# Mixed tiles written to DRAM and read back scattered, in place of an on-chip scatter for each tile

## The diff under test

For feature tiles 0 to 55 of each half, SyncE stores the whole mixed tile (128 partitions x 1 KB) to a scratch tensor `dz` in DRAM with one DMA, and the buffer is free when that store has landed. Once tile 55 of a half is stored (two tiles later in the sequence, at places 110 and 115 of 128), ScalarE issues four DMAs that read the 56 tiles back into 112 partitions of `zmix`, 16 KB for each partition and DMA. `mix64` waits for the load of its quarter. Tiles 56 to 63 of each half are still scattered on chip. The wait for the spill of the normalised input (`x2_out[1]`), whose memory `zmix` of half 1 reuses, moves from the first scatter of half 1 to the load.

```diff
+THROUGH = 56
+LOAD_AT = {UP_AT[(THROUGH - 1, h)] + 2: h for h in range(2)}
+
+def stored_before(i, parity):
+    return sum(1 for k in range(parity, i, 2) if UP_SEQ[k][0] < THROUGH)
+
+def spread_before(i, parity):
+    return sum(1 for k in range(parity, i, 2) if UP_SEQ[k][0] >= THROUGH)
...
+    dz = nc.dram_tensor("zscratch", [2, 64, 128, 512], BF16, kind="Internal").ap()
+    zl = [dz[half].rearrange("m (b w) n -> (m b) w n", b=2) for half in range(2)]
...
         def mix64(half, j):
+            if j % 8 == 0:
+                t.wait_ge(zl_in[half][j // 8], 16)
...
-        t.wait_ge(zs_out[last0 % 2], 32 * (last0 // 2 + 1))
-        t.wait_ge(zs_out[1 - last0 % 2], 32 * (last0 // 2))
+        for parity in range(2):
+            t.wait_ge(zs_out[parity], 32 * spread_before(last0 + 1, parity))
         mix64(0, 0)
...
         def take_z(i):
             s.wait_ge(pe_z, i + 1)
-            if i >= 2:
-                s.wait_ge(zs_out[i % 2], 32 * (i // 2))
+            if i >= 2 and UP_SEQ[i - 2][0] < THROUGH:
+                s.wait_ge(zd_out[i % 2], 16 * stored_before(i, i % 2))
+            elif i >= 2:
+                s.wait_ge(zs_out[i % 2], 32 * spread_before(i, i % 2))
             s.copy(out=z_t[i % 2][:, :], in_=pZ[i % 2]).then_inc(sc_z, 1)
 
         for i, (m, half) in enumerate(UP_SEQ):
+            if i in LOAD_AT:
+                h = LOAD_AT[i]
+                for parity in range(2):
+                    s.wait_ge(zd_out[parity], 16 * stored_before(UP_AT[(THROUGH - 1, h)] + 1, parity))
+                if h == 1:
+                    s.wait_ge(x2_out[1], 256)
+                for c in range(4):
+                    s.dma_start(out=z3[h][0:2 * THROUGH, 16 * c:16 * c + 16, :],
+                                in_=zl[h][0:2 * THROUGH, 16 * c:16 * c + 16, :]).then_inc(zl_in[h][c], 16)
...
         def scatter64(i):
             m, half = UP_SEQ[i]
-            if i == UP_AT[(4, 1)]:
-                y.wait_ge(x2_out[1], 256)
             y.wait_ge(sc_z, i + 1)
+            if m < THROUGH:
+                y.dma_start(out=dz[half, m], in_=z_t[i % 2][:, :]).then_inc(zd_out[i % 2], 16)
+                return
             for b in range(2):
                 y.dma_start(out=z3[half][2 * m + b:2 * m + b + 1, :, :],
                             in_=z_t[i % 2][64 * b:64 * b + 64, :]).then_inc(zs_out[i % 2], 16)
```

More of the change, by code:

```diff
@@ L319, in build_program @@
     cz_out, cz_in = sem("cz_out"), sem("cz_in")
+    zd_out = [sem("zd_out0"), sem("zd_out1")]
+    zl_in = [[sem(f"zl{h}_in{c}") for c in range(4)] for h in range(2)]
     ring_in = [sem(f"ring{k}") for k in range(SLOTS)]
@@ L622, in tensor_program @@
             if d == 1:
-                t.wait_ge(zs_out[0], 32 * 64)
-                t.wait_ge(zs_out[1], 32 * 64)
+                for parity in range(2):
+                    t.wait_ge(zs_out[parity], 32 * spread_before(128, parity))
                 mix64(1, 0)
```

## What the kernel has to compute

```python
x = fwht(x * SU_ug) / SCALE                        # 2048 features
x_up   = x @ W_up.T   * (Wscale_ug[:INTER] * SCALE)
x_gate = x @ W_gate.T * (Wscale_ug[INTER:] * SCALE)
x = silu(x_gate) * x_up                            # INTER = 8192 features
x = fwht(x * SU_dp) / SCALE                        # the transform over 8192 features
x = x @ W_down.T * (Wscale_dp * SCALE)
```

## Baseline

| | |
|---|---|
| time, median of 3 runs | 1911.76 us (1909.52 to 1912.06) |
| the profiled execution, slowest core | 1911.3 us (cores 1907.5 to 1911.3) |
| TensorE matmuls busy | 1844.5 us, 97% of the span |
| ScalarE / VectorE / GpSimd busy | 483.4 / 359.6 / 224.1 us |
| DMA, casting queue (weights, GpSimd) | 132.42 MB, 52.2% of 16 engines |
| DMA, hardware queue (SyncE) | 44.07 MB, 13.4% of 16 engines |
| up, gate and down matmul groups | 463.7, 463.6 and 457.0 us, 2,048 matmuls each |

### One profiled run, no edit

The page is one execution under the profiler, slowest core; times in us unless marked ns, Lnnn a source line. Parts: engine busy times, 40 slices in busy tenths (PEclk is TensorE's granted clock), DMA queues, the critical chain, the costliest instruction groups (busy, mean ns, idle before and its releaser), DMA issues.

```text
span 1911.3 us, 24781 instructions; the slowest of 8 cores (1907.5 to 1911.3 us)
## 1 busy us (share of the span) xinstructions
PE 1844.5 (97%) x9112; PEld 811.9 (42%) x9112; DVE 359.6 (19%) x580; ACT 483.4 (25%) x733; POOL 224.1 (12%) x334
## 2 busy tenths in 40 slices
PE   6999999999989999999999999999989999999994
PEld 2433333444434444444444444444434444444442
DVE  0233333153501011011101101110152000000015
ACT  0277776644111111111111111111241000000001
POOL 3000100075600000000000000000000000000100
PEclk9999999999999999999999999999999999999997
DMA  9536723547898788787787886877922534544525
GB/s 145 83 54 101 111 45 98 113 81 125 124 152 105 86 97 94 89 94 94 92 93 91 97 91 88 99 94 85 115 25 50 96 70 83 99 71 81 98 42 176
DMA packets 84899, 178.07 MB, mean 93 GB/s; under 512 B 12432, under 2 KB 45328, under 8 KB 84784
## 3 DMA queue, kind: packets, MB, share of 16 engines
q0 software_dynamic: 40848, 132.42, 52.2%
q1 hardware_dynamic: 43936, 44.07, 13.4%
HBM read 273.08 MB, written 12.59 MB: 149 GB/s over the span
## 4 chain that ended last, share of the span: by engine, by line
PE 88%; DMA 5%; DVE 2%; issue 2%; ACT 1%; POOL 1%; DVEq 0%; ACTq 0%; SPq 0%; POOLq 0%
PE ps L644 22%; PE ps L565 22%; PE ps L549 22%; PE ps L401 10%; PE ps L414 2%; PE ps L430 2%; DMA xbuf<-x 2%; DVE zmix L914 2%; DMA wslot<-wu 2%; PE ps L433 1%; PE ps L535 1%; PE ps L581 1%; DMA wslot<-wg 1%; PE ps L449 1%; PE ps L457 1%
## 5 line engine op out<-in xcount | busy, mean ns | idle before, releaser
L549 PE MATMUL ps<-xm,wslot 128*128 128x512 bf16 x2048 | 463.7, 379 | 4.0 <-DMA wslot<-wu 4.0
L565 PE MATMUL ps<-xm,wslot 128*128 128x512 bf16 x2048 | 463.6, 379 | 2.2 <-DMA wslot<-wg 2.2
L644 PE MATMUL ps<-zmix,wslot 128*128 128x512 bf16 x2048 | 457.0, 379 | 0.9 <-DVE zmix L914 0.9
L549 PEld LDWEIGHTS ps<-xm,wslot 128*128 128x128 bf16 x2048 | 200.0, 98 | 246.9 <-issue 6.7
L565 PEld LDWEIGHTS ps<-xm,wslot 128*128 128x128 bf16 x2048 | 200.1, 98 | 244.3 <-issue 3.5
L644 PEld LDWEIGHTS ps<-zmix,wslot 128*128 128x128 bf16 x2048 | 200.1, 98 | 243.1 <-issue 2.1
L909 DVE SCALAR_TENSOR_TENSOR hact<-ps,fmisc,silu 128x512 bf16<-128x512 f32 x128 | 96.0, 750 | 793.6 <-ACT silu L758 793.6
L758 ACT ACTIVATE silu<-ps,fmisc 128x512 f32<-128x512 f32 x128 | 87.9, 687 | 367.5 <-PE ps L565 367.5
L746 ACT CAST zt<-ps 128x512 bf16<-128x512 f32 x128 | 74.9, 585 | 385.9 <-PE ps L535 380.9
L696 ACT ACTIVATE e<-ps 128x1024 bf16<-128x1024 f32 x192 | 148.4, 808 | 62.4 <-PE ps L414 62.4
L401 PE MATMUL ps<-xbuf,wq 128*128 128x512 bf16 x512 | 126.4, 381 | 0.0
(11 more groups left out here) (104 smaller groups left out, 907.3 us busy)
## 6 DMA issues: line engine op xcount, KB each, us to landing
wslot<-wu POOLq DMA_DIRECT2D x68, 512.0 KB, 11.4
wslot<-wg POOLq DMA_DIRECT2D x68, 512.0 KB, 8.9
wslot<-wd POOLq DMA_DIRECT2D x64, 512.0 KB, 5.8
zmix<-zt SPq DMA_DIRECT2D x256, 64.0 KB, 9.3
wq<-wq POOLq DMA_DIRECT2D x16, 512.0 KB, 7.4
wo<-wo POOLq DMA_DIRECT2D x16, 512.0 KB, 11.3
r<-x SPq DMA_DIRECT2D x8, 1024.0 KB, 12.4
wkv<-wkv POOLq DMA_DIRECT2D x8, 512.0 KB, 21.5
```

What stands on the lines that cost most here:

```text
L549: mm = t.matmul(pU[i % 2], w93[at_u % SLOTS][:, k, :], xm3[half][:, k, :], start=(k == 0), stop=(k == 15))
L565: mm = t.matmul(pG[i % 2], w93[at_g % SLOTS][:, k, :], xm3[half][:, k, :], start=(k == 0), stop=(k == 15))
L644: mm = t.matmul(pU[d % 2], w93[at_d % SLOTS][:, v % 16, :], z3[half][:, v, :], start=(v == 0), stop=(v == 63))
```

## A guess before measuring

The prediction took TensorE to bound the kernel where the change acts, with waits for weights on the path at the stage's beginning; 1911.8 less 4 gave about 1907.5 us, range 1903 to 1920.

## Timing with the edit

Change in run time: +0.99%.

The changed kernel takes 1930.25 us (median), against 1911.23 us for the kernel before in the same comparison: ratio 1.0099, 95% interval 1.0085 to 1.0114. It is about 1% slower; about 4 us less had been forecast, and the time lies above the stated range. Medians are over all executions of a kernel; the ratios leave out those in which a die ran slower at a lower granted clock (one of the five here, 2161.22 us).

The account below looks back on a forecast made before the run.

Parts of the forecast that it names:

- the on-chip scatter costs TensorE nothing in the middle of the up and gate stage: Middle of the up and gate stage: TensorE is full, scatter cost on DMA engines is hidden, so removing it buys nothing.
- the stores would free the DMA engines while the weight ring fills: Start of up and gate stage: a store replaces two scatters a tile, removing about 4 of 6.2 us of weight waits.
- the loads fit, under 1 us: From first load to last up tile and beyond: 14.7 MB read back, estimated 141 us, costs under 1 us.
- The other way that the prediction named: From first load on, loads crowd out weights and scattered tiles: 13 us less 4 gained, about 1921 us; slower: chance 0.24.
- The addition: Whole kernel: the sum of the forecast, 1911.8 - 4 = about 1907.5 us, with under 1 us allowed for the loads.

## Afterwards

### Why the prediction was wrong

The main cause: the loads that read the tiles back are issued four at a time, 7.3 MB at once, and keep the DMA engines full (a share of about 1) from 1250 to about 1340 us. The small stores and scatters of the current mixed tiles, for which ScalarE then waits, take 15 to 28 us to land, where a scatter took 7.5 to 10.0 before. A mixed tile comes every 7.12 us and has two buffers, so ScalarE waits for a buffer (61.8 us in all: 44.8 for scatters, 17.0 for stores). The SiLU behind that wait comes late, and TensorE stands 18.7 us and then runs at the lower clock for three blocks, another 5.8 us. With the loads issued singly and one more buffer, the same bytes by the same way, the kernel took 1908.27 us instead of 1930.25. The DMA engines were just as full there (shares of 1.06 to 1.11 from 1260 to 1360 us), and TensorE was busy without a gap in that stretch. So full engines alone did not cost the time; late landing against too few buffers did.

Point by point:

- That the on-chip scatter costs TensorE nothing in the middle of the up and gate stage was right: the DMA share there fell from 0.82 to 0.49 (800 to 900 us), and 465 matmuls still fill 100 us.
- That the stores would free the DMA engines while the weight ring fills, at the beginning of the stage, was right (the share over 530 to 550 us fell from 1.29 to 1.02), its size too small: 4 of the 6.2 us of weight waits were expected to go, and all of them went. With only the first eight tiles of each half stored, they went as well, and the kernel took 1907.75 us. That this is close to the 1907.5 forecast for the full change is chance: more was won and part of it lost again at the end.
- The step that failed is "the loads fit, under 1 us"; 24.1 us were measured. It set 14.7 MB against the free DMA throughput, an estimated 141 us against 128 to the end of the stage and the mixing of half 0. As a sum of bytes it was even too careful: the engines moved 233 GB/s from 1250 to 1340 us where 179 had been taken as full, and each load landed in 26.1 us (median). The kernel before already showed more than 179: 252 GB/s from 320 to 340 us. But what the loads delay is not their own reader. It is a tile of 128 KB that has to land within about two tiles' time, and its time to land was never put into the sum.
- The other way that the prediction named, loads that crowd out the weights and the tiles still scattered, at a price of 13 us and a time of about 1921, had the right place and half of the mechanism. The stored and scattered tiles were held up until TensorE stood still. The weights landed later too (14.7 and 19.9 us between 1240 and 1345 us, 9.0 and 11.7 before), but their ring of 9 slots took that up, and TensorE waited for none. The price came from the filling of the ring, where the waits are for weights, and left out the lower clock: 24.1 us were measured. Its 1921 lay just outside the stated range, which ended at 1920.
- The addition is slightly off: 1911.8 less 4, with up to 1 for the loads, is 1907.8 to 1908.8 and not 1907.5. That changes nothing in the outcome.
- The two buffers and ScalarE's fixed order of work stood in the kernel before, where a scatter landed in 9.3 us with 14.2 us from one use of a buffer to the next. That small room of about 5 us, and not the DMA share, was the number to look at.

Why the third buffer alone gave only 1921.41 us: ScalarE also issues the loads, and before the second group it stands 17.9 us in that run, for a store that lands late beside the first. With a third buffer and that group three tiles later it was 1912.98. With two buffers and the loads issued singly it was 1915.92: each remedy alone left part of the cost.

Left open is how much of the late landing is due to the length of the loads' runs: with runs of 1 KB scatters and stores landed sooner (10.9 and 7.0 us instead of 14.7 and 10.6), but the issue of the loads then held ScalarE, and the time was 1941.64 us. Open too is what is full: all 8 cores read their tiles back at the same time, and no run tells the core's own DMA engines from memory that cores may share.

The clock: TensorE's granted clock over 1280 to 1290 us was 0.66, where its lower level is 0.5 (1.2 of 2.4 GHz), after a stand of 4.44 us; the 16 gate matmuls that followed took 5.82 us instead of 3.62. The Trainium skill, "TensorE: Matmul & The Clock Gate", section "What's actually happening", says that the slow state is the default and that activity lifts it; the trace agrees: TensorE stood before it fell, and after that slow block the next 16 matmuls took 3.62 us again.

### What to carry to other kernels

When large transfers are added beside small ones that a buffer's release hangs on, put the small ones' time to land under load against the time from one use of that buffer to the next; a sum of bytes against free throughput does not show it. Issue the large ones in pieces and give the small ones one buffer more. Keep the issue off an engine whose order of work the critical path runs through (not tried here), or at least not behind a wait on a transfer that the large ones delay. A gain in one stretch and a loss in another are seen only if the stretches are costed apart: here 6 us were won at the beginning and 24 lost at the end.

### What the runs showed of the hardware

- Two on-chip scatters a tile, each into a single partition, took far more of the DMA engines' time than one store of the same bytes to DRAM. At 92 and 93 GB/s the share fell from 0.82 to 0.49 (800 to 900 us). Most of that is the weights beside them: for the same 7.34 MB their queue's share fell from 66.7% to 43.0%, that of the tiles' own queue from 15.3% to 6.0%. The weights (up, gate) landed in 6.4 and 6.5 us instead of 11.4 and 8.9. Whether the single target partition, the way on chip or the number of DMAs makes it was not separated.
- Issuing a DMA can hold the engine that issues it for long: four loads of 1.8 MB in runs of 1 KB took 21.12 and 23.20 us to issue, the same four in runs of 16 KB 1.87 and 2.07 us.
- A DMA share of about 1 does not give the bytes. With the loads beside the weights the engines of a core moved 233 GB/s at a share of 1.03 (1250 to 1340 us); while the ring of weights filled in the kernel before, 149 at a share of 1.29 (530 to 550 us); and while that kernel loaded `x`, 252 at 0.85 (320 to 340 us).
